# Reordering the opening and the drain of a pipelined cross-attention and feed-forward kernel

### Which function is being tuned?

```python
x = x + xattn(layernorm(x), ctx, Wq, Wk, Wv, Wo, bo)   # softmax(q k^T / 8) v, then @ Wo + bo
x = x + ffn(layernorm(x), w_gate, w_up, w_down)

def _act_quant(x):                 # per token
    scale = 127.0 / clip(max(abs(x), axis=-1), 1e-05)
    return clip(round(x * scale), -128, 127) / scale
def _weight_quant(w):              # ternary
    scale = 1.0 / clip(mean(abs(w)), 1e-05)
    return clip(round(w * scale), -1, 1) / scale
def _bitlinear(x, w): return einsum('bsi,oi->bso', _act_quant(x), _weight_quant(w))
def ffn(x, ...): return _bitlinear(silu(_bitlinear(x, w_gate)) * _bitlinear(x, w_up), w_down)
```

### What was edited?

Step 0 orders each engine's operations anew: the statistics of x move, the third V fill goes behind the scores and the first next G, and ScalarE's copy of the ternary weights goes to the end of the step. V fills 10 and 11 go from step 1 to step 2, and the two extra fills with them. On GpSimd the bias addition goes from k = 3 to k = 1 and the context's low part from k = 2 to k = 3; on ScalarE the context's high part goes from k = 2 to k = 3. In steps 60 to 63 VectorE's last reciprocal stands ahead of the hidden rounding. In the drain (steps 64 to 67) VectorE has an order of its own. No operation is added or taken away.

```diff
--- before.py
+++ after.py
@@ -40,7 +40,7 @@
 V_CHUNKS = len(V_CUTS) - 1
 V_FILLS = V_CHUNKS * HC
 V_LEAD = 3
-FIRST_FILLS = ((0, 7), (7, 12), (12, 15))
+FIRST_FILLS = ((0, 7), (7, 10), (10, 15))
 
 FIRST_BANKS = (3, 0, 1, 3)
 
@@ -465,14 +465,14 @@
                 if next_group(i):
                     if k == 0:
                         norm_rstd(g + 1, 1 - p)
+                    elif k == 1:
+                        if i >= GROUP:
+                            pool.wait_ge(y_added, i - 1)
+                        add_bias(1 - p)
                     elif k == 2:
                         xt_rest(g + 1, 1 - p)
-                        if next_group(i + GROUP):
-                            ctx_lo_part(g + 2, p)
-                    elif k == 3:
-                        if i >= GROUP:
-                            pool.wait_ge(y_added, i - 3)
-                        add_bias(1 - p)
+                    elif next_group(i + GROUP):
+                        ctx_lo_part(g + 2, p)
                 split_next_g(2)
                 hidden_scale()
                 second_scales()
@@ -555,7 +555,7 @@
                         act.activation(part, part, ACT.Exp, scale=rstd1[:, p, k:k + 1]).then_inc(exp_done, 1)
 
                 def ctx_ahead():
-                    if k == 2 and next_group(i) and next_group(i + GROUP):
+                    if k == 3 and next_group(i) and next_group(i + GROUP):
                         act.wait_ge(v_ready, turn * V_FILLS + (12 if p == 0 else 20))
                         ctx_hi_part(g + 2, p, turn + 2)
 
@@ -586,33 +586,33 @@
                         act.wait_ge(fdeq_done, i - 1)
                         act.activation(th, gate_ps[:, :], ACT.Tanh, scale=fdeq[:, q, 0:1]).then_inc(gate_tanh_done, 1)
                 if i == 0:
+                    ctx_hi_part(0, 0, 1)
+                if i == 0:
                     lead_at(0)
                 if i == 0:
-                    ctx_hi_part(0, 0, 1)
+                    lead_at(1)
+                if i == 0:
+                    lead_at(2)
+                if i == 0:
+                    first_g(0, 4)
+                if i == 0:
+                    lead_at(3)
+                if i == 0:
+                    first_g(4, 8)
+                ctx_ahead()
                 if i == 0:
                     xt_lead(0, 0)
                 if i == 0:
-                    lead_at(1)
-                ctx_ahead()
-                if i == 0:
-                    first_g(0, 4)
-                if i == 0:
-                    lead_at(2)
-                if i == 0:
-                    lead_at(3)
-                if i == 0:
-                    first_g(4, 8)
+                    ctx_hi_part(1, 1, 1)
                 if i == 0:
                     lead_wp(0)
                 if i == 0:
                     lead_wp(1)
                 if i == 0:
-                    ctx_hi_part(1, 1, 1)
+                    first_g(8, 12)
                 if i == 0:
                     lead_wp(2)
                 if i == 0:
-                    first_g(8, 12)
-                if i == 0:
                     lead_wp(3)
                 if i == 0:
                     first_g(12, 16)
@@ -620,11 +620,11 @@
                     copy_extra(0)
                 if i == 0:
                     copy_extra(1)
+                copy_next_g(0)
                 if i == 0:
                     copy_extra(2)
                 if i == 0:
                     copy_extra(3)
-                copy_next_g(0)
                 copy_next_g(1)
                 copy_v(*fills[0]) if fills else None
                 copy_pt(0)
@@ -637,17 +637,17 @@
                 copy_x2t()
                 exp_scores(1, 12, HEADS)
                 copy_next_g(3)
-                if i == 0:
-                    whole_weights()
                 copy_v(*fills[2]) if len(fills) > 2 else None
+                if i == 2:
+                    copy_extra(0)
                 if k == 1 and next_group(i):
                     xt_lead(g + 1, 1 - p)
-                if i == 1:
-                    copy_extra(0)
-                if i == 1:
+                gate_tanh()
+                if i == 2:
                     copy_extra(1)
-                gate_tanh()
                 whole_h()
+                if i == 0:
+                    whole_weights()
 
             steps(step)
 
@@ -710,6 +710,8 @@
                 e, r = (j + 1) % 2, j % 2
                 hidden, second, scores = runs(i - 3), runs(i - 2), runs(i)
 
+                drain = not scores
+
                 def h_silu():
                     dve.wait_ge(gate_tanh_done, i - 2)
                     dve.scalar_tensor_tensor(gs, th, 1.0, gate_ps[:, :], ALU.add, ALU.mult).then_inc(gate_used, 1)
@@ -834,92 +836,126 @@
                                                  x1[:, b % GROUP, :], ALU.mult, ALU.add).then_inc(down_added, 1)
                 if i == 0:
                     center_wq(0)
+                if second and not drain:
+                    x2_stats()
                 if i == 0:
                     center_wq(1)
                 if i == 0:
                     split_at(0)
-                if second:
-                    x2_stats()
+                if i == 0:
+                    stats_pair(0, 0, 1, 0)
                 if i == 0:
                     split_at(1)
-                if hidden:
+                if i == 0:
+                    first_g(0, 4)
+                if i == 0:
+                    split_at(2)
+                if i == 0:
+                    split_at(3)
+                if i == 0:
+                    first_g(4, 8)
+                if i == 0:
+                    stats_pair(0, 0, 1, 2)
+                if i == 0:
+                    split_wp(0)
+                if i == 0:
+                    split_wp(1)
+                if i == 0:
+                    first_g(8, 12)
+                if hidden and not drain:
                     h_silu()
-                if i == 0:
-                    first_g(0, 4)
-                if i == 0:
-                    split_at(2)
-                if second:
+                if second and not drain:
                     x2_mean()
                 if i == 0:
-                    split_at(3)
-                if i == 0:
-                    first_g(4, 8)
-                if i == 0:
-                    stats_pair(0, 0, 1, 0)
-                if i == 0:
-                    stats_pair(0, 0, 1, 2)
-                if i == 0:
-                    split_wp(0)
-                if i == 0:
-                    split_wp(1)
-                if hidden:
+                    split_wp(2)
+                if i == 0:
+                    split_wp(3)
+                if i == 0:
+                    first_g(12, 16)
+                if hidden and not drain:
                     h_times_up()
                 if i == 0:
-                    split_wp(2)
-                if i == 0:
-                    first_g(8, 12)
-                if i == 0:
-                    split_wp(3)
-                if i == 0:
-                    first_g(12, 16)
-                if i == 0:
                     ternary_weights(0)
-                if i == 0:
-                    stats_pair(1, 1, 1, 0)
                 if scores:
                     s_max(0)
-                if i == 0:
-                    stats_pair(1, 1, 1, 2)
+                if hidden and not drain:
+                    h_max()
                 if i == 0:
                     ternary_weights(1)
-                if hidden:
-                    h_max()
                 if scores:
                     s_shift(0)
-                if hidden:
+                if i == 0:
+                    stats_pair(1, 1, 1, 0)
+                if hidden and not drain:
                     h_step()
                 if scores:
                     s_max(1)
-                if second:
+                if second and not drain:
                     x2_norm()
-                if hidden:
+                if i == 0:
+                    stats_pair(1, 1, 1, 2)
+                if hidden and not drain:
                     h_scale()
-                if second:
+                if second and not drain:
                     x2_max()
                 if scores:
                     s_shift(1)
-                if second:
+                if second and not drain:
                     x2_step()
-                if second:
+                if i == 0:
+                    ternary_weights(2)
+                if second and not drain:
                     x2_scale()
-                if i == 0:
-                    ternary_weights(2)
                 if k in (1, 2) and next_group(i) and next_group(i + GROUP):
                     stats_pair(g + 2, p, turn + 2, 2 * k - 2)
-                if second:
+                if second and not drain:
                     x2_round()
                 if scores:
                     s_sum(0, 0, 12)
-                add_y()
+                if not drain:
+                    add_y()
                 if scores:
```

(145 more changed lines are left out.)

### Where does the old version spend its time?

How to read it: one execution, slowest core, us unless ns; L and a number is a source line. 1 busy time by engine, 2 the same in 40 slices (tenths; PEclk the granted TensorE clock), 3 DMA queues, 4 the chain that set the end, 5 groups by cost and what they waited for, 6 DMA issues and landing times.

```text
span 679.5 us, 15066 instructions
## 1 busy us (share of the span) xinstructions
PE 636.8 (94%) x4538; PEld 557.8 (82%) x4538; DVE 609.7 (90%) x1637; ACT 567.2 (83%) x1274; POOL 495.4 (73%) x778
## 2 busy tenths in 40 slices
PE   8799999999999999999999999999999999999763
PEld 7578889888888888888888888888888888887551
DVE  5948999999999999999999999999999999999995
ACT  5668889989888898989889898988989898887543
POOL 1557888797878878787977878787778878876340
PEclk9989999999999999999999999999999999999996
DMA  6455556455365645546564553656455464545210
GB/s 219 125 151 152 172 146 176 137 160 156 106 181 158 191 125 154 156 111 183 147 189 136 151 158 106 175 149 188 134 156 162 117 180 123 167 137 147 70 54 16
DMA packets 172303, 98.88 MB, mean 146 GB/s; under 512 B 5824, under 2 KB 165440, under 8 KB 172224
## 3 DMA queue, kind: packets, MB, share of 16 engines
q1 hardware_dynamic: 172224, 97.93, 50.5%
HBM read 53.34 MB, written 44.56 MB: 144 GB/s over the span
## 4 chain that ended last, share of the span: by engine, by line
PE 39%; ACT 17%; DVE 16%; POOL 14%; issue 11%; DMA 1%; SPq 0%; DVEq 0%; ACTq 0%
PE score_ps L1068 11%; POOL prob L429 10%; PE free_ps L1050 7%; POOL g_lo L422 4%; ACT prob L555 4%; ACT g_hi L502 3%; PE v_ps L1004 3%; ACT g_full L526 3%; PE v_ps L1006 2%; PE v_ps L1005 2%; ACT prob_t L518 2%; ACT vst L534 2%; DVE hbuf L721 2%; DVE hmax L726 2%; PE score_ps L1092 2%
## 5 line engine op out<-in xcount | busy, mean ns | idle before, releaser
L422 POOL TENSOR_TENSOR g_lo<-g_full,g_hi 128x308 fp32r<-128x308 f32 x240 | 196.3, 818 | 117.1 <-ACT g_full L526 117.1
L429 POOL TENSOR_TENSOR prob<-prob,rowrcp 128x924 f32<-128x924 f32 (+1 forms) x128 | 158.3, 1254 | 7.7 <-DVE rowrcp L809 7.7
L1068 PE MATMUL score_ps<-vp,prob_t 128*128 128x128 f32 (+1 forms) x1280 | 153.7, 275 | 4.2 <-DVE prob L800 4.2
L1068 PEld LDWEIGHTS score_ps<-vp,prob_t 128*128 128x128 f32 (+1 forms) x1280 | 147.9, 192 | 4.9 <-DVE prob L800 4.9
L518 ACT ACTIVATE prob_t<-free_ps 128x512 f32<-128x512 f32 (+1 forms) x192 | 95.8, 531 | 33.2 <-PE free_ps L1050 32.7
L804 DVE TENSOR_REDUCE rowsum<-prob 128x12 f32<-128x924 f32 (+1 forms) x128 | 100.7, 786 | 8.3 <-ACT prob L555 8.0
L793 DVE TENSOR_REDUCE rowmax<-score_ps 128x12 f32<-128x924 f32 (+1 forms) x128 | 101.0, 789 | 7.6 <-PE score_ps L1096 7.6
L555 ACT ACTIVATE prob<-prob,rstd 128x924 f32<-128x924 f32 (+1 forms) x128 | 103.1, 806 | 4.0 <-DVE prob L800 4.0
L1050 PE MATMUL free_ps<-ident,prob 128*128 128x128 f32 (+1 forms) x640 | 93.0, 275 | 12.9 <-POOL prob L429 12.7
L800 DVE TENSOR_TENSOR prob<-score_ps,rowmax 128x924 f32<-128x924 f32 (+1 forms) x128 | 101.0, 789 | 0.1
L534 ACT ACTIVATE vst<-v_ps 122x512 f32<-122x512 f32 (+1 forms) x158 | 95.3, 603 | 5.8 <-PE v_ps L1006 5.8
(11 more groups left out here) (119 smaller groups left out, 1534.5 us busy)
## 6 DMA issues: line engine op xcount, KB each, us to landing
vp<-vp_dram SPq DMA_DIRECT2D x64, 576.0 KB, 4.5
vp_dram<-vst SPq DMA_DIRECT2D x64, 308.0 KB
vp_dram<-vst SPq DMA_DIRECT2D x32, 256.0 KB
vp_dram<-vst SPq DMA_DIRECT2D x32, 180.0 KB
xt_in<-xt_dram SPq DMA_DIRECT2D x16, 256.0 KB, 4.4
x_in<-x_dram SPq DMA_DIRECT2D x16, 256.0 KB, 4.7
vp_dram<-vst SPq DMA_DIRECT2D x32, 128.0 KB
out_dram<-out_sb SPq DMA_DIRECT2D x16, 256.0 KB, 4.6
```

The costliest lines, as they stand in the source:

```text
L422: pool.tensor_tensor(lo, g_full[:, n % 2, :].rearrange("p (b k) -> p b k", b=GROUP), hi.bitcast(F32), ALU.subtract).then_inc(g_split, 1)
L429: pool.tensor_tensor(part, part, rowrcp[:, j % 2, h0:h1].unsqueeze(2) .broadcast_to([128, h1 - h0, KEYS]), ALU.mult).then_inc(p_ready, 1)
L1068: last = pe.matmul(y_ps, prob_t[0:P_ROWS[c], c, :], vp[0:P_ROWS[c], s, c, :], start=(c == 0), stop=(c == P_CHUNKS - 1))
```

### How fast was the old version?

| | |
|---|---|
| time before, median of 3 | 684.49 us (684.01 to 685.23) |
| the profiled execution: its time, its span | 681.06 us, 679.5 us |
| mean granted TensorE clock | 0.986 |
| PE / VectorE busy | 636.8 us (94%) / 609.7 us (90%) |
| ScalarE / GpSimd busy | 567.2 us (83%) / 495.4 us (73%) |
| the chain that ended last | PE 39%, ACT 17%, DVE 16%, POOL 14%, issue 11%, DMA 1% |

### What was predicted before the run?

The prediction saw a software pipeline without one limiting engine, waits alternating between PE, GpSimd, ScalarE and VectorE. Gains 2.5 + 1.3 + 0.7 + 0.3 = 4.8 us, less 0.8, gave 4.0: 680.5 us, range 677.6 to 683.4.

### What happened to the run time?

| | before | after |
|---|---|---|
| median | 684.68 us (684.01 to 685.23, 4 runs) | 678.25 us (677.05 to 680.3, 4 runs) |
| the profiled execution: time, span | 681.06, 679.5 us | 680.3, 678.6 us |
| mean granted clock of the profiled execution | 0.986 | 0.983 |

The account below looks back on a forecast made before the run.

Parts of the forecast that it names:

- PE past its V product in step 0 2.5 us earlier: Step 0: statistics moved, scores before the third V fill and the ternary copy last bring PE past its V product 2.5 us earlier.
- 1.3 us for two V fills taken out of step 1: Step 1 drops two V fills, a chain costing 1.6 us each; lighter step 2 takes them in for part: 1.3 us gained.
- The opening as 3.8 us: Steps 0 to 2: the earlier V product (2.5 us) and the moved V fills (1.3 us) together give about 3.8 us.
- 0.8 us taken off for what other engines absorb: Whole kernel: 0.8 us subtracted from the summed gain of 4.8 us because other engines absorb it, leaving 4.0 us.
- The middle (bias addition and context split moved) as nothing: Middle batch steps: moving bias and context split fills GpSimd's idle time of over 1 us per step, counted as nothing.
- 0.7 us in the drain, and 0.1 us in each of four steps: End: rounding no longer before the last-but-one addition 0.4 us, same order one step earlier 0.3; hidden reciprocal 0.1 each, 0.3.
- The strongest way to the other side: Four late steps: rounding waits for both GpSimd multiplications, losing 2.8 us; opening under 1 us too, near 686.3 us; slower 0.04.

### Why was the prediction right in its direction and range, and where it was mis-sized?

The time fell 6.4 us, from 684.68 to 678.25 us; 680.5 was forecast, 677.6 to 683.4 as its range. The main cause is the new order of step 0: with it alone the kernel took 679.32 us, 5.5 us under the 684.81 us of before beside it. It acts in two ways. The engines reach step 1 earlier, 3.6 us in the trace. And TensorE, with less waiting in step 0, runs less of the opening at 1.2 GHz: before, its mean granted clock was 0.91, 0.92 and 0.83 in the three windows from 24 to 54 us; with the order of step 0 alone 1.00, 1.00 and 0.83; with the whole change 1.00 in all three. The clock is a large part of the difference between the medians: among executions with a mean granted clock of 0.986, two of before took 681.06 and 681.09 us, three with the order of step 0 alone 679.29 to 679.41, and one of the changed kernel 677.99, so at a like clock 1.7 of the 5.5 us are left, and 3.1 of the 6.4. These are few executions, and the mean counts falls anywhere in the kernel, so the split is rough.

- **PE past its V product in step 0 2.5 us earlier: right.** The trace has 2.3 us (30.05 instead of 32.33). VectorE's first maximum comes 1.75 us earlier, and the time from its start to that of the shift falls from 4.6 to 3.3 us. Which of the moves in step 0 does it was not run apart.
- **1.3 us for two V fills taken out of step 1: near, and partly by another way.** Against the kernel with the order of step 0 alone, the moved fills with the context split and the bias give 679.32 - 678.35 = 1.0 us. In the traces of the order alone and of the whole change, moving the fills makes step 1, from maximum to maximum, 4.8 us shorter and step 2 2.35 us longer. The prediction saw two waits of 1.6 us go and a part come back; in the 4.8 us is also a fall of the clock (0.83 from 44 to 54 us with the fills in step 1, 1.00 without), which it didn't count.
- **The opening as 3.8 us: this term was mis-sized, and is the step that failed.** It measured 6.5 us (678.35 us with opening and middle, ends undone, against 684.81). What was left out is TensorE's clock. The prediction worked from the durations of a trace whose PE ran at half clock in two stretches, about 32 to 36 and 46 to 49 us, one of them from the very V product that it costed, and has no term for that; and the usual execution of before lost more to the clock (mean 0.980) than the profiled one (0.986). Adding 13 matmuls that nobody reads to the kernel before, in PE's idle time there, kept the clock at 1.0 from 24 to 54 us and took 3.1 us off; 7 of them, in step 0 only, 2.8 us. So about half of the gain can be had by the clock without any reordering. How much of the rest, 3.3 us by subtraction, is the order itself is not shown, since order and clock aren't independent. The fillers brought the median of the mean clocks from 0.980 to 0.985, the change without its ends to 0.989, and in the filler kernels' profiled executions the clock still fell between 18 and 24 us, where in the changed kernel's it did not; so the clock's share is probably more than 3.1 us.
- **0.8 us taken off for what other engines absorb: wrong.** None was: the lead of step 4 was still there at step 60 (4.36 and 4.41 us), as the period of four steps did not change.
- **The middle (bias addition and context split moved) as nothing: right.** Alone, 684.58 us, ratio 0.9994 (0.9976 to 1.0013). It isn't without use: the old place of the context's high part waits for a V fill that the change moves from step 1 to step 2, so by the code those fills could not move without it; no run tried it.
- **0.7 us in the drain, and 0.1 us in each of four steps, entered in the sum as 0.3 where four times 0.1 is 0.4: the mechanism is in the trace, the gain isn't in the medians.** With only the ends changed, each step from the first maximum of step 60 to that of step 63 took 9.80 instead of 9.86 us, and the piece from step 63's first maximum to the end 30.74 us, against 31.3 to 31.8 us in five traces with the old ends at a like clock there (mean 0.75 to 0.77). The time was 684.0 against 684.81 us, ratio 0.9991 (0.9968 to 1.0014), but between executions at a like mean clock, 0.979 to 0.981, the medians differ by 1.0 us. With everything else changed, the ends moved the median by 0.1 us (678.35 to 678.25). In the profiled execution of the changed kernel the clock fell behind the first maxima of steps 61 and 63 and in the drain, and one such fall made a step 10.96 us long instead of 9.80. Two of the ten executions with only the ends changed had a mean clock of 0.976, lower than in all 37 executions of before beside the experiments (0.978 to 0.986), and were slower than all of them. That points to new ends that save about 1 us and sometimes lose it to the clock; where it fell in those two is not recorded, so this stays open.
- **The strongest way to the other side, the rounding waiting for both of GpSimd's multiplications: did not happen.** VectorE's hidden rounding, 0.48 us long where no multiplication runs beside it, took 1.39 us in the new order and 1.60 in the old, where it starts 0.2 us earlier. It ended at 623.39 us, ahead of the second multiplication's end (both together ran from 621.38 to 623.96), so it waited for the first only. The Trainium skill (SBUF — State Buffer, "Who interferes with whom") says that VectorE in a two-port mode and GpSimd exclude each other, and that whoever issues first has the shared ports for the whole instruction. The trace agrees: the first multiplication had started 0.6 us ahead of the rounding, which took 1.39 instead of 0.48 us. It adds that the waiting rounding finished ahead of the second multiplication, though the reciprocal that this one needs was done 1.0 us before the first multiplication ended.

The gain in the times (6.4 us) is larger than the lead in the two traces (4.4 us) since the execution of before that was profiled was one of its shortest. Of 19 runs of before, the three with a mean granted clock of 0.985 or 0.986 took 681.09 to 682.55 us, the sixteen with 0.978 to 0.982 took 683.77 to 685.47 us. The four of the changed kernel have 0.983 to 0.989.

### What carries over to other kernels?

Look at the granted clock of the opening before you cost an order by its durations: where PE waits for others while it still has work, the waiting can be paid again in matmuls at half speed, as here, and closing the wait can give back both. A few unread matmuls in a gap that other engines set are a cheap test of how much of a loss is the clock. Where the clock varies between executions, compare the profiled execution's own time with the median of the runs first (a trace from the short end hides what the change removes), and compare executions at a like mean clock beside the medians.

### What did the runs show of the hardware that was not expected?

- Adding work made the kernel faster: 13 unread matmuls, 681.6 us instead of 684.66; PE was busy 9.04 instead of 7.32 us of the window from 24 to 34 us, and the clock 1.00 instead of 0.91.
- One filled gap of 1.9 us in step 0 also kept the clock up some 12 us later, in step 1, where PE's 0.69 us gaps were left as they were (granted clock 1.00 in the trace; 681.89 us). With the order of step 0 alone, the same 0.69 us gaps in step 1 did go with a fall (0.83 from 44 to 54 us). So which stretch of work decides about a fall is not to be read from the gap just before it. The Trainium skill (TensorE: Matmul & The Clock Gate, "What's actually happening") says that the slow clock is the default state and activity releases it. The trace agrees as far as it goes: from 24 to 34 us the clock was 1.00 where PE was busy 9.04 us, and 0.91 where it was busy 7.32 us.
- The same instructions meet different falls. Up to there all five profiled kernels with the old opening have the same instructions, but the clock between 18 and 24 us was 1.00 in two (the kernel before, the one with only the middle changed), 0.56 in the one with only the ends changed and 0.72 in both with fillers; the first maximum of step 0 started at 24.98 and 25.02, at 27.32, and at 26.34 and 26.48 us. PE stood idle 2.0 us ahead of a G product in all five, at 19.0 to 19.6 us. With the new opening, which leaves 0.39 us of that gap in the trace of the changed kernel, the clock stayed at 1.00 there and the maximum started at 23.19 to 23.23 us in all three kernels profiled with it.
